# Moving one half of a recurrent layer earlier and reordering what follows the attention

## The chip, the cores and the metric

The kernel runs on all 8 cores of one Trainium2 chip, each core working for itself on its own share of the rows. The metric is the device time, in microseconds (us), of the slowest core from one launch. A core has five engines with instruction streams of their own, each strictly in order: TensorE (PE, matrix products and transposes into the PSUM banks, weights loaded by PEld), VectorE (DVE), ScalarE (ACT), GpSimd (POOL) and SyncE (SP, which here issues the DMAs). They wait for each other by semaphores.

## The reference, cut to what matters

Two layers work on tokens of shape 4 x 1024 x 128. Both halves of a layer read the same normalised rows.

```python
x  = L0_attn_tokens                                  # (4, 1024, 128)
xn = _layernorm(x)
x  = x + attention(xn) + rwkv_ffn(xn)                # layer 0: 8 heads of 64, causal, gated
xn = _layernorm(x)
x  = x + delta_rule(xn) + binarised_ffn(xn)          # layer 1

# delta_rule: 4 heads of 32; q, k, v = silu(4-tap causal conv(xn @ W_in)), q and k normalised;
# a, b, o = sigmoid gates of xn @ W_ctrl + b_ctrl (a scaled into 0.01..0.99)
def step(state, inp):
    qt, kt, vt, at, bt, ot = inp
    old   = einsum('bhvk,bhk->bhv', state, kt)
    erase = einsum('bhv,bhk->bhvk', old, kt)
    write = einsum('bhv,bhk->bhvk', vt, kt)
    state = at * (state - bt * erase) + bt * write   # 32 x 32 for each head
    read  = _rmsnorm(einsum('bhvk,bhk->bhv', state, qt))
    out   = ot * (read @ W_out + b_out) * ramp

# binarised_ffn: out = gelu(x @ bw1.T + b1) @ bw2.T + b2, with bw = mean|w| * sign(w)
```

## The kernel before

Two cores share a batch; each writes 512 rows. Every core runs the same program over 1024 rows, 8 tiles of 128: a core that owns a first half gets 512 rows of padding ahead of it. Layer 1 works on two halves of 512 tokens: half 0 (s=0), of which only the final state matters, and half 1 (s=1), whose rows are written out.

**Layer 0's attention** is a pipeline over 34 slots: slot p makes the scores of one tile and one pair of heads (32 such units), and the exponentials, the turning of the weights (Pbuf to PT, L1525) and the product with V (L1562) of the units before. At the end of a tile, VectorE makes the scales gsb of its 8 heads (L2160), TensorE turns them (`turn_scales`, L1580), VectorE scales the output (OT, shown as xT_OT, L2169) and `attention_out` projects it (L1596), whereupon VectorE adds the result to X (L2148). Each slot p also calls `extras(2p)` and `extras(2p+1)`: other work in small portions. A table FRONT says at which k of these the portions of half 0's layer 1 run, SOLVE_ROWS says it for the rows of its solve:

```python
"keys": {53: 1}, "kk": {54: 0, 55: 1, 56: 2, 57: 3}, "solve": 58}
SOLVE_ROWS = {59: (1, 2, 3), 60: (4, 5, 6), 61: (7, 8), 62: (9, 10), 63: (11,), 64: (12, 13), 65: (14, 15)}
```

**Layer 1 of one half** goes as follows, with the names that the rows use. Front: moments, xn, turning (`f_xn`), products with W_in and the convolution (for half 1 both at once, as 4 taps for each of k, v, q: `l_conv(1)`, `(2)`, `(0)`, L1184), clamp and silu (ce L1855, cy L1849), gates (ctl), norm of the keys (ss, rt, rn), turned keys (`f_keys`), and products of keys with keys (`f_kk`, L1289), whose decayed form is Lc (L1932). Solve: 32 x 32 triangular systems in the sub-blocks of 32 tokens, two by two; Dc (L2055) and Lt prepare it, 15 rows of back substitution (`solve_rows`: terms L2067 and a reduction L2071) do the half-size systems, `solve_turn` lays the inverses out (Dt L2082 to Zc), `solve_spread` copies them into the diagonal blocks of Tx (L2096). Join: Y = Zc Bx and ZY = Yc Tx on TensorE (`b_y`, `b_zy`, L1300), then Zc (L1949) and Tx (L1939) on VectorE (`b_join`). W = Tx Rv (`b_w`), copied to Wv; `b_ab` (L1357) and `b_maps` (Yc L1973, Ac, then copies into the tile Ax, shown as Qp, L1980 on VectorE and L891 on ScalarE) give each sub-block's map of the state. States: for 16 sub-blocks one product (`b_state`, L1374) on TensorE and one addition (St, L1988) on VectorE, each waiting for the other; half 1's first starts from half 0's last. Read-out, half 1 only: Px (spread by ScalarE, L783), P times W (`b_pw`, L1300 Wv,Qp), Mo turned (L1347), its products with the states (`b_ms`, L1388), rd, its norm rdn, turned (L1400), times W_out (L1408), gated, and added to acc (res, L2034), in the parts that READS names.

The feed-forward block of half 1 is `f_hidden` (L1210) and `b_ffn_out` (L1254). GpSimd prepares operands: Bm, gam_b, laX, decI, Rv, Kd, ogr and others (L551).

Nothing plans the order: each engine's function `after_attention` (and the code after VectorE's slot loop) is a written list. Semaphores are counted by name; the lists of PSUM banks (`hidden_bank`, `out_bank` and others) and the `reader` names in `turn_scales` and `attention_out` say whose reading frees a bank.

## Time and profile before

| | |
|---|---|
| median of 3 runs | 343.03 us (342.25 to 343.34) |
| profiled execution | 342.76 us |
| its span, slowest core (all cores) | 340.6 us (337.4 to 340.6) |
| PE busy | 271.2 us, 80% |
| PEld busy | 189.8 us, 56% |
| DVE busy | 205.7 us, 60% |
| ACT busy | 135.5 us, 40% |
| POOL busy | 67.8 us, 20% |
| chain that ended last | PE 61%, DVE 22%, ACT 10%, issue 4% |

All rows are of the core with the longest span. The span has two regimes. Up to 232 us, attention: TensorE is busy nearly all the time. Behind it, 106 us of layer 1's second half with the end of its first: there TensorE and VectorE take turns, and the granted clock of TensorE (two levels, 2.4 GHz and 1.2 GHz; a figure between is a mean over a stretch) falls several times.

### The profile page before, as it was taken

To read this page: it belongs to the slowest core of one execution; us is meant where nothing else is said; L and a number is where in the kernel's file an instruction comes from. 1 tells how busy PE (TensorE), PEld (TensorE's weight loads), DVE (VectorE), ACT (ScalarE), POOL (GpSimd) and SP (SyncE) were. 2 spreads that over 40 slices of the span, in tenths; PEclk is the share of its full clock that TensorE was granted. 3 is DMA by queue.
4 is the path that set the end of the run, shared out by engine and by line. 5 is a ranking of instruction groups with operands and counts; after the bars stand their busy time and mean duration, and the time that the engine had idled before them with its cause. 6 is when DMAs were issued, how large, how long until landed. Compare 5 with 4: busy or idle time off the path is not lost.

```text
span 340.6 us, 6585 instructions; the slowest of 8 cores (337.4 to 340.6 us)
## 1 busy us (share of the span) xinstructions
PE 271.2 (80%) x2599; PEld 189.8 (56%) x2599; DVE 205.7 (60%) x467; ACT 135.5 (40%) x314; POOL 67.8 (20%) x70
## 2 busy tenths in 40 slices
PE   0398879979499999899999999761987968887852
PEld 0245555455355476575776777551574834877831
DVE  2525544664835466577884669968467779452443
ACT  1223431524335364657844455341153362334010
POOL 2200120001972000055513000501051181010000
PEclk9999765959969999999999999977696989997965
DMA  5841000000000000000000000000000000000001
GB/s 120 183 122 64 2 1 0 2 0 0 2 0 0 2 1 3 2 0 2 0 2 3 3 2 3 0 2 0 0 0 4 1 2 0 2 2 2 2 2 31
DMA packets 9549, 4.83 MB, mean 14 GB/s; under 512 B 5168, under 2 KB 9136, under 8 KB 9520
## 3 DMA queue, kind: packets, MB, share of 16 engines
q1 hardware_dynamic: 9520, 4.42, 5.2%
q8 instruction: 21, 0.34, 0.4%
q14 instruction: 8, 0.07, 0.1%
HBM read 4.15 MB, written 0.26 MB: 13 GB/s over the span
## 4 chain that ended last, share of the span: by engine, by line
PE 61%; DVE 22%; ACT 10%; issue 4%; DMA 1%; POOL 0%; SPq 0%; DVEq 0%; ACTq 0%
PE ps_all L1562 10%; PE ps_all L1542 10%; PE ps_all L1525 9%; PE ps_all L1130 5%; PE ps_all L1300 4%; DVE terms L2067 2%; PE ps_all L1596 2%; PE ps_all L1184 2%; PE ps_all L1374 2%; ACT PT L989 2%; DVE nb L2177 2%; PE ps_all L1580 2%; ACT ce L774 2%; DVE gsb L2160 2%; DVE Tt L2071 2%
## 5 line engine op out<-in xcount | busy, mean ns | idle before, releaser
L2177 DVE TENSOR_REDUCE nb<-ps_all 128x1 f32<-128x128 f32 (+7 forms) x64 | 45.3, 750 | 22.6 <-PE ps_all L1549 22.4
L1562 PE MATMUL ps_all<-PT,V 128*64 128x128 f32 x576 | 40.5, 286 | 9.6 <-ACT PT L989 9.4
L1525 PE MATMUL ps_all<-ident,Pbuf 128*128 128x128 f32 x288 | 47.4, 295 | 0.9 <-ACT Pbuf L998 0.9
L2049 DVE COPY PT<-ps_all 128x384 f32<-128x384 f32 (+3 forms) x48 | 25.2, 554 | 37.8 <-PE ps_all L1525 37.4
L998 ACT ACTIVATE Pbuf<-ps_all,nb 128x128 f32<-128x128 f32 (+7 forms) x64 | 46.8, 743 | 1.2 <-DVE nb L2177 1.2
L989 ACT ACTIVATE PT<-ps_all 128x384 f32<-128x384 f32 (+3 forms) x48 | 21.9, 489 | 57.7 <-PE ps_all L1525 57.5
L1562 PEld LDWEIGHTS ps_all<-PT,V 128*64 128x64 f32 x576 | 32.8, 142 | 16.7 <-issue 15.7
L1542 PE MATMUL ps_all<-K,Qp 64*128 64x512 f32 (+3 forms) x192 | 41.6, 539 | 0.1
L1525 PEld LDWEIGHTS ps_all<-ident,Pbuf 128*128 128x128 f32 x288 | 33.6, 149 | 7.6 <-issue 4.6
L1542 PEld LDWEIGHTS ps_all<-K,Qp 64*128 64x128 f32 x192 | 16.7, 195 | 16.5 <-issue 15.4
L1184 PE MATMUL ps_all<-x1T_last,taps 128*128 128x512 f32 x24 | 16.3, 820 | 2.3 <-DVE Lc L1932 0.9
L774 ACT ACTIVATE ce<-ce 128x512 f32<-128x512 f32 x15 | 9.5, 631 | 16.9 <-DVE ce L1855 16.6
L1374 PEld LDWEIGHTS ps_all<-St,Qp 128*128 128x128 f32 x64 | 10.5, 199 | 9.7 <-DVE St L1988 6.1
L1988 DVE TENSOR_TENSOR St<-ps_all,Bc 128x32 f32<-128x32 f32 x32 | 6.0, 188 | 16.1 <-PE ps_all L1374 15.9
L1580 PE MATMUL ps_all<-ident,gsb 128*128 128x128 f32 x32 | 6.8, 349 | 11.1 <-DVE gsb L2160 11.1
L1006 ACT ACTIVATE Rn<-ps_all 128x512 f32<-128x512 f32 x8 | 4.8, 598 | 26.5 <-PE ps_all L1580 26.5
L2067 DVE TENSOR_TENSOR terms<-Tt,Lt 128x2 f32<-128x2 f32 (+14 forms) x30 | 14.7, 492 | 0.6
L1374 PE MATMUL ps_all<-St,Qp 128*128 128x32 f32 x64 | 12.0, 271 | 3.8 <-DVE St L1988 2.9
L510 POOL TENSOR_TENSOR ce<-cy 128x512 f32<-128x512 f32 x2 | 2.1, 1040 | 57.1 <-ACT cy L709 57.1
L998 ACT ACTIVATION_READ_ACCUMULATOR Pbuf<-ps_all,nb 128x1 f32 x64 | 13.4, 210 | 0.0
L2041 DVE COPY K<-ps_all 128x512 f32<-128x512 f32 x8 | 5.5, 691 | 12.3 <-PE ps_all L1130 12.3
L1549 PEld LDWEIGHTS ps_all<-causal,identb 128*128 128x128 bf16 x64 | 3.7, 98 | 15.8 <-issue 15.3
(259 smaller groups left out, 480.1 us busy)
## 6 DMA issues: line engine op xcount, KB each, us to landing
taps<-taps_dram SPq DMA_DIRECT2D x1, 768.0 KB, 4.6
X<-in_L_attn_tokens_dram SPq DMA_DIRECT2D x2, 256.0 KB, 3.9
hT<-in_L_ffn_w_dram SPq DMA_DIRECT2D x2, 256.0 KB, 5.7
kqT<-in_L_attn_wv_dram SPq DMA_DIRECT2D x1, 256.0 KB, 4.7
wq_sb<-in_L_attn_wq_dram SPq DMA_DIRECT2D x1, 256.0 KB, 4.8
wk_sb<-in_L_attn_wk_dram SPq DMA_DIRECT2D x1, 256.0 KB, 6.1
wo_sb<-in_L_attn_wo_dram SPq DMA_DIRECT2D x1, 256.0 KB, 6.6
Tt<-unit_dram SPq DMA_DIRECT2D x1, 256.0 KB, 8.6
```

The costliest lines, as they stand in the source:

```text
L774: ins = act.activation(out, src, func, **kw)
L989: act.activation(turned_weights(p, 1)[:, first * P:last * P], turn_bank(part)[:, 0:(last - first) * P], ACT.Copy).then_inc(S("PTb_copied"), 1)
L998: act.activation(weights_of(p, hh)[:, 0:W], heads_banks(p, hh)[:, 0:W], ACT.Exp, bias=nb[:, u:u + 1], accum_out=rs[:, u:u + 1]).then_inc(S ...
L1130: pe.matmul(bank(at + c), weights[:, 2 * pair:2 * pair + 2, :].rearrange("p h e -> p (h e)"), TT[:, half * HALF:(half + 1) * HALF], start= ...
L1184: ins = pe.matmul(bank(qkv_bank(1, i)), taps[:, i, k, :], x1T_last[:, k:k + CH * P], start=(k == 0), stop=(k == 3))
L1374: pe.matmul(state_bank(s), Ax[:, n % NB, n // NB, :], St[:, state_before(s, n), :], start=True, stop=True).then_inc(S(f"AS{n}_done"), 1)
L1525: ins = pe.transpose(turn_bank(part)[:, (j - first) * P:(j - first + 1) * P], weights_of(p, hh)[:, j * P:(j + 1) * P], ident[:, :])
L1542: pe.matmul(heads_banks(p, hh)[:, c * 512:c * 512 + w], Qp[r, tile, pair, :], K[r, pair, c * 512:c * 512 + w], start=True, stop=False)
L1562: ins = pe.matmul(bank(5)[64 * hh:64 * hh + 64, pair * P:(pair + 1) * P], V[:, j, (2 * pair + hh) * E:(2 * pair + hh + 1) * E], turned_wei ...
L2049: v.tensor_copy(turned_weights(p, 0)[:, first * P:last * P], turn_bank(part)[:, 0:(last - first) * P]).then_inc(S("PTa_copied"), 1)
L2067: v.tensor_tensor(part, Tt[:, 0:i, :, 0:i].rearrange("p c b j -> p b c j"), Lt[:, 0:i, :, i].rearrange("p j b -> p b j").unsqueeze(2).to_b ...
L2177: v.tensor_reduce(nb[:, u:u + 1], heads_banks(p, hh)[:, 0:W], AX.X, ALU.max, negate=True).then_inc(S("max_ready"), 1)
```

## The change

Half 0's front runs one to four steps of k earlier in the attention slots, mostly two (one slot); its solve ends in slot 32, and its turn, spread and the first half of its Y product join the last slots. Behind the attention, TensorE finishes half 0's join ahead of half 1's front; half 0's W and maps come ahead of half 1's key products; its 16 states are mixed with half 1's convolution, gates, hidden layer and feed-forward output on TensorE, and with the rows of half 1's solve on VectorE. Half 1's join, W and P times W are then single blocks. The 16th state of half 1, which nothing reads, is left out. Reads are in three parts (2, 1 and 1 tiles) instead of two. The copies of half 0's W go from ScalarE to VectorE. On GpSimd some operations get an explicit wait or move back: `merge_below(1)` (Bm) waits for Lt, `decay_diagonal(1)` (decI) for Dt, ogr comes later. The feed-forward output and the bias are added to X in the other order.

```diff
-        FRONT = {"stats": 35, "xn": 36, "turn": 37, "x1T": 37, "qkv": {1: 39, 0: 40, 2: 41}, "tap": 41,
...
-                 "keys": {53: 1}, "kk": {54: 0, 55: 1, 56: 2, 57: 3}, "solve": 58}
-        SOLVE_ROWS = {59: (1, 2, 3), 60: (4, 5, 6), 61: (7, 8), 62: (9, 10), 63: (11,), 64: (12, 13), 65: (14, 15)}
-        READS = [(1, 0, 2), (1, 2, CH)]
+        FRONT = {"stats": 35, "xn": 36, "turn": 37, "x1T": 37, "qkv": {1: 38, 2: 39},
...
+                 "keys": {51: 1}, "kk": {52: 0, 53: 1, 54: 2, 55: 3}, "solve": 56}
+        SOLVE_ROWS = {57: (1, 2, 3), 58: (4, 5, 6), 59: (7, 8), 60: (9, 10), 61: (11, 12), 62: (13,), 64: (14, 15)}
+        READS = [(1, 0, 2), (1, 2, 3), (1, 3, CH)]
 # GpSimd
+            g.wait_ge(S("conv1_done"), count("conv1_done", 1))
             g.memset(St[:, :, :], 0.0).then_inc(S("back_zero"), 1)
...
+            g.wait_ge(S("Lt_ready"), count("Lt_ready", 1))
             merge_below(1, 1)
             last_keys(1, 1)
+            g.wait_ge(S("Dt_ready"), count("Dt_ready", 1))
             decay_diagonal(1, 1)
+            last_out_gates(1)
 # TensorE: readers of banks in turn_scales and attention_out
-                    reader = ("qkv1_ready", "tok1_copied", "", "Lc_ready")[tile - 4]
+                    reader = ("qkv2_ready", "dec_ready", "Lc_ready", "Lc_ready")[tile - 4]
...
-                    reader = ("qkv2_ready", "gam_ready")[tile - 4]
+                    reader = ("ctl0_raw", "tok2_copied")[tile - 4]
 # TensorE: slot loop and after_attention
+                if p == NP + 1:
+                    b_y(0, (0,))
                 if out_of(p) is not None:
                     attention_out(out_of(p))
...
+                b_y(0, (1,))
+                b_zy(0)
                 f_xn(1)
...
+                for k in range(4):
+                    l_conv(2, (k,))
+                    b_state(0, k)
+                for k in range(4):
+                    l_conv(0, (k,))
+                    b_state(0, 4 + k)
...
-                for n in range(CH * NB):
+                b_pw(1)
+                for n in range(CH * NB - 1):
                     b_state(1, n)
-                    if n < GH // 2:
-                        b_pw(1, (2 * n, 2 * n + 1))
 # VectorE: slot loop, then the list behind it
+                if k == 64:
+                    solve_turn(0)
+                    solve_spread(0, (0, 1))
+                if k == 65:
+                    solve_spread(0, (2, 3))
...
-            solve_end(0)
+            b_join(0)
             l_clamp(1)
...
-            b_join(0, (0,))
+            b_w(0, (1,))
             f_norm(1)
-            b_join(0, (1,))
+            b_maps(0, 0)
             f_kk(1, 1)
             solve_start(1, 1)
-            solve_rows(1, range(1, 9))
+            solve_rows(1, (1, 2, 3))
+            b_state(0, (0,))
+            solve_rows(1, (4, 5))
+            b_state(0, (1,))
```

The order on TensorE at the end of the attention, before: the last turns of the weights (Pbuf), the turning of the last scales (gsb), the product with V, the last projection (wo_sb), and half 1's front (xn, taps).

```order
L1562 MATMUL ps_all<-PT,V 64x128 x16
L1525 MATMUL ps_all<-ident,Pbuf 128x128 x8
L1580 MATMUL ps_all<-ident,gsb 128x128 x4
L1525 MATMUL ps_all<-ident,Pbuf 128x128 x8
L1562 MATMUL ps_all<-PT,V 64x128 x16
L1596 MATMUL ps_all<-wo_sb,xT_OT 128x128 x4
L1163 MATMUL ps_all<-ident,xn 128x128 x4
L1184 MATMUL ps_all<-x1T_last,taps 128x512 x4
```

The same place in the changed kernel:

```order
L1537 MATMUL ps_all<-ident,Pbuf 128x128 x16
L1589 MATMUL ps_all<-ident,gsb 128x128 x4
L1574 MATMUL ps_all<-PT,V 64x128 x16
L1305 MATMUL ps_all<-Zc,Bx 128x128 x5
L1305 MATMUL ps_all<-Zc,Bx 128x96
L1305 MATMUL ps_all<-Zc,Bx 128x64
L1305 MATMUL ps_all<-Zc,Bx 128x32
L1605 MATMUL ps_all<-wo_sb,xT_OT 128x128 x4
L1305 MATMUL ps_all<-Zc,Bx 128x128 x5
L1305 MATMUL ps_all<-Zc,Bx 128x96
L1305 MATMUL ps_all<-Zc,Bx 128x64
L1305 MATMUL ps_all<-Zc,Bx 128x32
```

The scales are turned behind both turns of the weights; half of Y (the four rows of Zc,Bx) stands ahead of the last projection, and the other half, with all of ZY behind it, ahead of half 1's xn.

VectorE in half 1's solve, before, from its 11th row (terms 11x11) to the 14th:

```order
L2067 TENSOR_TENSOR terms<-Tt,Lt 128x2x11x11
L2071 TENSOR_REDUCE Tt<-terms 128x2x11
L1973 TENSOR_TENSOR Yc<-decI,ps_all 128x512
L1975 STREAM_TRANSPOSE Ac<-Yc 128x512
L1980 COPY Qp<-Ac 32x16x32 x2
L2067 TENSOR_TENSOR terms<-Tt,Lt 128x2x12x12
L2071 TENSOR_REDUCE Tt<-terms 128x2x12
L1988 TENSOR_TENSOR St<-ps_all,Bc 128x32
L2067 TENSOR_TENSOR terms<-Tt,Lt 128x2x13x13
L2071 TENSOR_REDUCE Tt<-terms 128x2x13
L1988 TENSOR_TENSOR St<-ps_all,Bc 128x32
L2067 TENSOR_TENSOR terms<-Tt,Lt 128x2x14x14
```

And in the changed kernel from the 7th row to the 10th, with half 0's states (St) between:

```order
L2088 TENSOR_TENSOR terms<-Tt,Lt 128x2x7x7
L2092 TENSOR_REDUCE Tt<-terms 128x2x7
L2009 TENSOR_TENSOR St<-ps_all,Bc 128x32
L1868 TENSOR_SCALAR ce<-ps_all 128x512
L2088 TENSOR_TENSOR terms<-Tt,Lt 128x2x8x8
L2092 TENSOR_REDUCE Tt<-terms 128x2x8
L2009 TENSOR_TENSOR St<-ps_all,Bc 128x32
L2088 TENSOR_TENSOR terms<-Tt,Lt 128x2x9x9
L2092 TENSOR_REDUCE Tt<-terms 128x2x9
L2009 TENSOR_TENSOR St<-ps_all,Bc 128x32
L2088 TENSOR_TENSOR terms<-Tt,Lt 128x2x10x10
L2092 TENSOR_REDUCE Tt<-terms 128x2x10
```

Before, the first state stands behind the 12th row; now a state stands behind each row or two from the third row on, and the maps (Yc, Ac, Qp) are ahead of the solve.

TensorE's final states (St,Qp), before, with the last products of P times W (Wv,Qp):

```order
L1300 MATMUL ps_all<-Wv,Qp 128x128 x2
L1374 MATMUL ps_all<-St,Qp 128x32
L1300 MATMUL ps_all<-Wv,Qp 128x128
L1300 MATMUL ps_all<-Wv,Qp 128x64
L1374 MATMUL ps_all<-St,Qp 128x32 x4
L1347 MATMUL ps_all<-ident,Mo 128x128 x4
L1374 MATMUL ps_all<-St,Qp 128x32
L1388 MATMUL ps_all<-St,MoT 32x32 x16
L1374 MATMUL ps_all<-St,Qp 128x32
L1388 MATMUL ps_all<-St,MoT 32x32 x16
L1374 MATMUL ps_all<-St,Qp 128x32 x2
L1388 MATMUL ps_all<-St,MoT 32x32 x16
```

And in the changed kernel, where all of Wv,Qp stands ahead:

```order
L1305 MATMUL ps_all<-Wv,Qp 128x64
L1379 MATMUL ps_all<-St,Qp 128x32 x4
L1352 MATMUL ps_all<-ident,Mo 128x128 x4
L1379 MATMUL ps_all<-St,Qp 128x32 x2
L1393 MATMUL ps_all<-St,MoT 32x32 x16
L1379 MATMUL ps_all<-St,Qp 128x32 x2
L1393 MATMUL ps_all<-St,MoT 32x32 x16
L1379 MATMUL ps_all<-St,Qp 128x32 x4
L1393 MATMUL ps_all<-St,MoT 32x32 x16
L1379 MATMUL ps_all<-St,Qp 128x32
L1407 MATMUL ps_all<-ident,rdn 128x128 x2
L1379 MATMUL ps_all<-St,Qp 128x32
```

The turning of Mo moves from behind the 12th state to behind the fourth, and three of the four products with MoT and the first part's output come between the states.

## Rows read from the trace of the kernel before

**Rows 1.** Busy time by stretch: us, engines (instructions), granted clock, DMA share, GB/s.

```profile
232.10:244.80 12.70, 7.36 (x14) 3.51 (x15) 7.55 (x25) 1.10 (x4) 1.59 (x2) 0.60 0.00 0
244.80:262.70 17.90, 14.61 (x214) 11.88 (x213) 13.01 (x26) 8.07 (x17) 5.64 (x5) 0.85 0.01 2
262.70:286.50 23.80, 19.25 (x206) 12.20 (x204) 19.00 (x46) 11.67 (x18) 10.32 (x9) 0.90 0.00 1
286.50:313.30 26.80, 21.94 (x403) 20.49 (x404) 13.72 (x41) 9.61 (x18) 1.05 (x1) 0.94 0.01 2
313.30:338.40 25.10, 15.76 (x223) 13.33 (x221) 10.79 (x40) 2.21 (x8) 0.00 (x0) 0.74 0.02 7
```

**Rows 2.** TensorE's timeline: start, us, engine, line, operation, out<-in, count [idle before, releaser].

```profile
229.12 1.16 PE L1596 MATMUL ps_all<-wo_sb,xT_OT 128*128 128x128 f32 x8 [0.84 <-DVE xT_OT L2169]
236.76 1.12 PE L1163 MATMUL ps_all<-ident,xn 128*128 128x128 f32 x4 [6.48 <-DVE xn L1805]
238.56 6.17 PE L1184 MATMUL ps_all<-x1T_last,taps 128*128 128x512 f32 x8 [0.69 <-ACT x1T_last L774]
...
245.50 3.65 PE L1300 MATMUL ps_all<-Zc,Bx 128*128 128x128 f32 x32
...
282.44 1.10 PE L1184 MATMUL ps_all<-x1T_last,taps 128*128 128x512 f32 x2 [0.73 <-ACT hT L774]
...
303.22 1.28 PE L1289 MATMUL ps_all<-kqT 32*32 32x32 f32 x128 [0.73 <-ACT kqT L774]
...
320.91 0.41 PE L1374 MATMUL ps_all<-St,Qp 128*128 128x32 f32 x2 [0.28 <-DVE St L1988]
```

**Rows 3.** VectorE's timeline, end of the attention.

```profile
228.37 0.69 DVE L2169 TENSOR_TENSOR xT_OT<-ps_all,Rn 128x512 f32<-128x512 f32 x1 [2.67 <-PE ps_all L1562]
228.98 0.84 DVE L2067 TENSOR_TENSOR terms<-Tt,Lt 128x392 f32<-128x392 f32 x1
...
232.07 0.29 DVE L2148 TENSOR_TENSOR X<-X,ps_all 128x128 f32<-128x128 f32 x1
```

**Rows 4.** VectorE's timeline, half 1 from its key norm to its spread.

```profile
252.22 1.45 DVE L1939 COPY Tx<-Zc 32x256 f32<-32x256 f32 x4
253.71 1.12 DVE L1876 TENSOR_TENSOR rt<-rn 128x16 f32<-128x16 f32 x1
...
259.72 1.54 DVE L2055 TENSOR_SCALAR Dc<-Lc,masks 128x256 f32<-128x256 f32 x1
...
280.13 0.19 DVE L1988 TENSOR_TENSOR St<-ps_all,Bc 128x32 f32<-128x32 f32 x1 [2.21 <-PE ps_all L1374]
...
284.21 0.70 DVE L2082 STREAM_TRANSPOSE Dt<-Tt 128x512 f32<-128x512 f32 x1
...
286.49 0.83 DVE L2096 COPY Tx<-Tc 32x512 f32<-32x512 f32 x2
```

**Rows 5.** Groups by line, VectorE behind the attention: count | busy us, mean ns | idle before.

```profile
L2067 DVE TENSOR_TENSOR terms<-Tt,Lt 128x2 f32<-128x2 f32 (+14 forms) x15 | 7.5, 498 | 0.3
...
L2071 DVE TENSOR_REDUCE Tt<-terms 128x30 f32<-128x450 f32 (+14 forms) x16 | 5.5, 345 | 0.6
```

**Rows 6.** VectorE's waits behind the attention: us in total, times, longest us.

```profile
DVE St L1988 <- PE ps_all L1374: 15.9, 20, 2.2
```

**Rows 7.** ScalarE's timeline, half 1's Px, copy of Bc and Ax.

```profile
305.27 2.54 ACT L783 ACTIVATE Qp<-Pc_last 32x512 f32<-32x512 f32 x4 [1.66 <-DVE Pc_last L1919]
...
311.36 0.60 ACT L774 ACTIVATE Bc<-ps_all 128x512 f32<-128x512 f32 x1 [2.92 <-DVE Yc L1973]
312.04 1.27 ACT L891 ACTIVATE Qp<-Ac 32x512 f32<-32x512 f32 x2
```

**Rows 8.** GpSimd's timeline, half 1's Bm.

```profile
259.77 1.26 POOL L551 TENSOR_TENSOR Bm<-Lc,masks 128x512 f32<-128x512 f32 x1 [4.97 <-DVE Lc L1932]
```

**Rows 9.** VectorE's timeline, the last read and the last addition.

```profile
331.85 0.41 DVE L1996 TENSOR_TENSOR rd<-ps_all,Ov 128x256 f32<-128x256 f32 x1
...
337.93 0.42 DVE L2034 TENSOR_TENSOR res<-acc,rdn 128x256 f32<-128x256 f32 x1
```

## What the change will do, predicted before it ran

> **What bounds the kernel now.** I read first the busy time by stretch behind the attention [rows 1]: 106.3 us in five stretches, cut where VectorE adds the last tile to X, clamps half 1's keys, starts half 1's solve, has laid out its inverses, and where ScalarE has finished half 1's Ax. In none is an engine full: TensorE is busy 7.4 of 12.7, 14.6 of 17.9, 19.3 of 23.8, 21.9 of 26.8 and 15.8 of 25.1 us. So this part is bound by a chain that passes between engines, and the granted clock (0.60 of full in the first stretch, 0.74 in the last) makes TensorE's share of it longer. Then I read TensorE's timeline [rows 2] for what it waits for: 6.48 us for half 1's xn, after which the eight products of the convolution take 6.17 us, while two such products at 2.4 GHz later take 1.10. VectorE's timeline [rows 3, 4] shows what stands ahead of each such release, and its waits [rows 6] give the handovers of the states: 15.9 us in 20 waits, mean 0.8.
>
> The span is 340.6 us, and 2.16 us lie around it (342.76 profiled). That execution is 0.27 under the median of 343.03; I sum against 342.76 and add 0.27 at the end.
>
> **In the attention loop: 0.** The same instructions run in other slots. Half 0's portions meet new bank readers (five names in the two reader lists); a bank that is read late costs up to about a pair of ScalarE copies, 1.27 [rows 7], each. I take none, since each portion moves together with its reader; both bounds go to a rival below.
>
> **To the clamp of half 1's keys: -3.0.** Ahead of the last scaling (OT) VectorE gets rows 14 and 15, 3.09 together (228.98 to 232.07), Dt to Zc, 2.28 (284.21 to 286.49), and half the spread, 0.83: 6.2 [rows 3, 4]. It loses rows 11 to 13 there, each between the mean of 0.84 (0.498 + 0.345) [rows 5] and 1.55 (half of 3.09): I take 1.2, so 3.6. The other 2.6 fit its wait of 2.67 ahead of OT [rows 3], so OT stays at 228.4 to 229.1. TensorE has half of Y ahead of the last projection: 1.83, half of 3.65 [rows 2], from Zc at about 227.6 to 229.45. The projection's 1.16 then ends at 230.6 instead of 230.28, and X is added at once, not at 232.07 behind rows 14 and 15: 1.4 earlier, and xn could be turned at 235.3. But TensorE first has the other half of Y and all of ZY, 3 x 1.83 = 5.5, until 236.1: 0.65 earlier than 236.76. In return it does not idle for 6.48 us, and I take 2.4 GHz from there: the turn of xn 0.6 instead of 1.12 (half of it, an estimate), the convolution 4 x 1.10 = 4.4 instead of 6.17. 0.65 + 0.5 + 1.8 = 3.0. At the least, with the clock low, 0.65; at the most 4.4, if TensorE is done when xn is.
>
> **From there to the solve: -2.6.** Half of the join leaves the chain ahead of half 1's rt: copies of 1.45 and a subtraction like one of 0.41 [rows 4, 9]; a copy of W on VectorE (as OT, 0.69) takes its place: -1.2. rt took 1.12 for 128x16, while a larger addition takes 0.19; Dc took 1.54, while an operation on 128x256 takes 0.41 [rows 4, 9]. GpSimd's Bm ran beside Dc [rows 4, 8], and now waits for Lt, behind Dc. That gives -0.9 and -1.1. Half 0's maps now stand ahead of the keys on TensorE and of Lc on VectorE: 128 small products, as those of 1.28 [rows 2], partly beside VectorE's work: +0.6. Bounds: 0, if GpSimd only meets other operations, and -4.0, if the maps are hidden.
>
> A rule of the Trainium skill (SBUF — State Buffer, Who interferes with whom) says that VectorE and GpSimd share a pair of ports, that an operation of VectorE with two inputs in SBUF contends with a GpSimd operation that reads there, and that the holder of the pair blocks the other. The pair Dc and Bm agrees with it. It speaks for the gain here and against the next stretch, where it makes rival 4.
>
> **The solve: 0.** VectorE has 12.4 us of rows (7.5 + 5.5 less half 0's last reduction, about 0.6) [rows 5], 14 states of 0.19, three 128x512 operations of about 0.7 and the 2.28: 19.5, against 19.0 busy before. TensorE: 19.25 busy before [rows 1], less W (3.65) and the maps (1.3), plus nine more states of 0.41 and two pieces of the feed-forward output (32 products, 1.83): 19.8. Both gain half a microsecond in a stretch of 23.8 with some 4.5 of waits, the longest for a state 2.21 [rows 4]. Now each state has a row of the solve beside it, but each also holds the rows queued behind it on VectorE. Without waits -4.0; with 14 waits at the mean of 0.8, 11.2 instead of 4.5, +6.7. I take 0, between them.
>
> **From Zc to Ax: -2.8.** In a row on TensorE: last state and token turn 1.0, two feed-forward pieces 1.83, waits about 0.7, Y 3.65, ZY 3.65, keys 0.6, W 3.65, their products 1.28 [rows 2]: 16.3; two ScalarE copies between, 1.2. Then on ScalarE the last copy of W 0.6, Px 2.54, Bc 0.60, Ax 1.27 [rows 7]: 5.0. That is 22.5, and I add 1.5 for one fall of the clock, as the convolution lost 1.8: 24.0 against 26.8. The states that stood between these products before are gone. Bounds: 22.5 and 26.8.
>
> **From Ax to the end: -4.3.** P times W is one block of 3.65, of which 1.9 lies beside Bc and Ax: 1.8 remains. 15 states of 0.41 + 0.28 = 0.69 [rows 2]: 10.35, as the additions and waits repeat alike. The turn of Mo and the first part's norm and output between the states hold up some: 2.0. From the last read to the last addition it was 6.5 for two tiles (331.85 to 338.35) [rows 9]; now it is one tile, but the second part's norm stands ahead: 6.6, between 5.0 and 8.0. Sum 20.8 against 25.1. What was a whole round for the first part ahead of the second now lies among the states.
>
> Sum: -3.0 - 2.6 + 0 - 2.8 - 4.3 = -12.7; 342.76 - 12.7 + 0.27 = 330.3.
>
> **The rivals.**
> 1. The clock. If TensorE is granted 1.2 GHz through half 1's convolution and half of the solve, the first 2.3 of gain go (0.5 + 1.8), and two further convolutions cost 2 x 1.8 more, other products 1.0: 330.3 + 6.9 = 337.2. For it: 0.60 in the stretch where this falls now, and the handovers of the states leave TensorE idle in small pieces. Against it: 0.90 and 0.94 in the two stretches that already have such handovers [rows 1].
> 2. The moved front does not fit the slots. Five readers at 1.27 each: +6.4, so 336.7. For it: the loop waits in order, so a late bank stops all slots behind it. Against it: nothing that the moved portions need comes later than before.
> 3. Slower. The states hold VectorE's rows, and the rows hold TensorE's taps: the place is the solve, the price 14 times the mean wait w, less the 4.5 of waits that are there. At w = 1.3 the whole gain of 12.7 is used up with a microsecond over; at 1.4 it is 19.6 - 4.5 = 15.1, so 345.4. For it: the longest wait was 2.21. Against it: the mean over 20 was 0.8, where TensorE's pieces between states were longer (Y, ZY). With w from 1.16 to 1.3 no change can be told.
> 4. The shared ports. If each of the 10.32 us of GpSimd's work in the solve [rows 1] stopped VectorE, its 19.5 would be 29.8, 6.0 over the stretch, and Dc's 1.1 would stay: 337.4. The rule named above would have it so where both read SBUF. Against it: VectorE was busy 19.0 beside the same 10.32.
> 5. Better: no waits in the solve (-4.0), no fall of the clock (-1.5), the tail at 5.0 (-1.6): 323.2.
>
> **How the numbers follow.** The forecast holds 0.54, with an own range from 325 (the solve and the tail both at their lower ends) to 334 (half of the solve's upper end). Rivals: clock 0.16, loop 0.10, ports 0.07, better 0.04, no change 0.04, slower 0.05. What a measurement of this kernel can tell from no change is about 0.3%, 1.0 us. The range is 322 to 338: it takes in the better case and the three of 336.7 to 337.4, and leaves out no change and slower, and tails of the others. Faster 0.91, same 0.04, slower 0.05.
>
> **What would show it.** Right: X's last addition 1 to 2 us earlier; no idle of several us ahead of xn on TensorE, and the convolution under 5 us; rt and Dc under 0.5; the solve within 22 to 26 us with waits for the states below 0.8 each; from Ax to the last addition about 21 us, with 0.69 from state to state. Wrong: later slots in the attention, a granted clock under 0.8 in the solve, waits of 1.2 and more at most states, or operations of VectorE stretched beside GpSimd's. A tail of 8 us or more behind the last state would show that the third part costs what the second saved.

## The result, and the profile after

The changed kernel takes 336.38 us (median of 4, 335.85 to 338.12) against 343.14 for the kernel before on the same chip: ratio 0.9822, 95% interval 0.9801 to 0.9843. It is 6.1 us faster, where 12.7 were forecast; 330.3 was too low by 6, and 336.4 lies in the range of 322 to 338 but near its upper end. The profiled execution took 335.85 us with spans of 330.2 to 334.1. TensorE is busy 270.1 us (81%) and VectorE 207.4 (62%), nearly as before: what changed is the time spent waiting. In some executions of any of these kernels the cores of one die run some per cent longer at a lower granted clock; those are left out of the times and ratios below.

The same five stretches as in [rows 1], of core 0, the slowest: us, then busy time (and instructions) of PE, PEld, DVE, ACT and POOL, granted clock, DMA share, GB/s:

```profile
233.10:243.30 10.20, 9.52 (x62) 7.35 (x62) 6.06 (x26) 1.48 (x5) 0.00 (x0) 1.00 0.00 0
243.30:262.70 19.40, 11.73 (x308) 9.00 (x308) 12.21 (x23) 7.69 (x15) 5.92 (x6) 0.85 0.01 2
262.70:286.60 23.90, 19.17 (x85) 11.89 (x83) 20.51 (x52) 12.30 (x18) 10.53 (x9) 0.90 0.00 1
286.60:309.80 23.20, 20.38 (x395) 19.78 (x396) 12.32 (x31) 7.68 (x15) 2.73 (x3) 0.93 0.01 2
309.80:332.10 22.30, 15.43 (x191) 12.22 (x190) 11.63 (x49) 2.80 (x11) 0.00 (x0) 0.62 0.04 11
```

One core is not enough here, since the cores leave the attention up to 6 us apart. So I read the same marks from VectorE's timeline of all eight cores, and took the median of each stretch (us):

| stretch | before | after | change | forecast |
|---|---|---|---|---|
| start to X's last addition | 230.1 | 230.3 | +0.2 | -1.4 |
| to the clamp of half 1's keys | 12.7 | 10.2 | -2.5 | -1.6 |
| to the first row of half 1's solve | 17.9 | 19.6 | +1.7 | -2.6 |
| to Zc | 23.7 | 23.9 | +0.2 | 0 |
| to the end of Ax on VectorE | 26.5 | 23.1 | -3.4 | -2.8 |
| to the last addition | 25.4 | 22.6 | -2.8 | -4.3 |

Two stretches carry the miss: the one ahead of the solve (4.3 short) and the last (1.5 short). X's addition is 1.6 late against the forecast, which the next stretch partly makes up.

TensorE around the end of the attention and ahead of the solve (start, us, engine, line, operation, out<-in, count, idle before and its releaser; L1305 answers to L1300 of [rows 2], L1605 to L1596, L1192 to L1184):

```profile
221.87 1.22 PE L1537 MATMUL ps_all<-ident,Pbuf 128*128 128x128 f32 x8 [0.78 <-DVE PT L2070]
...
223.80 1.97 PE L1574 MATMUL ps_all<-PT,V 128*64 128x128 f32 x32
228.61 2.59 PE L1305 MATMUL ps_all<-Zc,Bx 128*128 128x128 f32 x16 [2.85 <-DVE Zc L2109]
231.02 2.05 PE L1605 MATMUL ps_all<-wo_sb,xT_OT 128*128 128x128 f32 x8
...
238.27 0.64 PE L1172 MATMUL ps_all<-ident,xn 128*128 128x128 f32 x4
239.59 3.70 PE L1192 MATMUL ps_all<-x1T_last,taps 128*128 128x512 f32 x8 [0.69 <-ACT x1T_last L781]
...
250.29 1.12 PE L1227 MATMUL ps_all<-laG,masks 128*128 128x512 f32 x2 [1.04 <-POOL laG L551]
251.35 1.37 PE L1362 MATMUL ps_all<-Wv,Kd 32*32 32x64 f32 x117
254.58 0.33 PE L1362 MATMUL ps_all<-Wv,Kd 32*32 32x64 f32 x11 [1.85 <-issue]
254.84 0.66 PE L1276 MATMUL ps_all<-ident,qk_n 128*128 128x128 f32 x4
256.22 1.19 PE L1294 MATMUL ps_all<-kqT 32*32 32x32 f32 x111 [0.73 <-issue]
259.59 0.37 PE L1294 MATMUL ps_all<-kqT 32*32 32x32 f32 x17 [2.17 <-issue]
260.89 2.05 PE L1192 MATMUL ps_all<-x1T_last,taps 128*128 128x512 f32 x2 [0.94 <-DVE Lc L1945]
```

The kernel before had this row where the scales are turned:

```profile
223.36 1.11 PE L1580 MATMUL ps_all<-ident,gsb 128*128 128x128 f32 x4 [3.71 <-DVE gsb L2160]
```

Four things are to be seen. The wait of 3.71 us for the scales is gone, as both turns of the weights now stand ahead of them: on all eight cores the product with V ends 9.9 us behind the last scores, where it was 13.3 or more before. But VectorE starts OT only 3.4 us behind that product (0.1 before, on all cores), since Dt to Zc and half the spread stand ahead of it, so OT comes no earlier: at 226.3 by the median, 226.4 before. Then the clock: the product with V ends at 225.8, TensorE idles 2.85 us for Zc, and behind that wait Y's half takes 2.59 and the projection 2.05, where [rows 2] has 1.16; the granted clock over 228.6 to 233.1 is 0.62. The convolution then runs at full clock, 3.70 instead of 6.17. And ahead of the solve TensorE stands still for 1.85 us inside half 0's map products (L1362) and for 2.17 us inside the key products (L1294). "issue" means that it waited for nothing the profile shows; there is no semaphore inside either block. All eight cores show both gaps (1.55 to 1.88 and 2.17 to 2.56 us); before, that place had only the 0.73 ahead of the key products.

VectorE, with the four operations of GpSimd that matter (POOL), from OT to half 1's spread:

```profile
229.20 0.69 DVE L2195 TENSOR_TENSOR xT_OT<-ps_all,Rn 128x512 f32<-128x512 f32 x1
...
233.11 0.29 DVE L2174 TENSOR_TENSOR X<-X,ps_all 128x128 f32<-128x128 f32 x1 [2.33 <-PE ps_all L1605]
...
244.88 1.16 DVE L1839 TENSOR_SCALAR ctl<-ctl 128x544 f32<-128x544 f32 x1
...
250.80 0.17 DVE L1889 TENSOR_TENSOR rt<-rn 128x16 f32<-128x16 f32 x1
...
260.78 0.44 DVE L2076 TENSOR_SCALAR Dc<-Lc,masks 128x256 f32<-128x256 f32 x1
...
263.07 0.94 DVE L2088 TENSOR_TENSOR terms<-Tt,Lt 128x8 f32<-128x8 f32 x1
...
283.17 1.35 DVE L2106 TENSOR_SCALAR Tc<-Dt,masks 128x256 f32<-128x256 f32 x1
284.44 1.44 DVE L2107 TENSOR_SCALAR Tc<-Dt,masks 128x256 f32<-128x256 f32 x1
...
288.69 1.70 DVE L2117 COPY Tx<-Tc 32x512 f32<-32x512 f32 x4
```

```profile
244.66 1.08 POOL L551 TENSOR_TENSOR decI<-dec,masks 128x512 f32<-128x512 f32 x1
...
262.73 1.26 POOL L551 TENSOR_TENSOR Bm<-Lc,masks 128x512 f32<-128x512 f32 x1 [8.33 <-DVE Lt L2081]
...
283.21 1.07 POOL L551 TENSOR_TENSOR decI<-dec,masks 128x512 f32<-128x512 f32 x1 [2.39 <-DVE Dt L2103]
284.24 1.41 POOL L551 TENSOR_TENSOR ogr<-sg,ramp 128x512 f32<-128x512 f32 x1
```

The kernel before had these two rows where the gates and the second row of the solve are made:

```profile
246.32 0.44 DVE L1826 TENSOR_SCALAR ctl<-ctl 128x544 f32<-128x544 f32 x1
...
263.12 0.17 DVE L2067 TENSOR_TENSOR terms<-Tt,Lt 128x8 f32<-128x8 f32 x1
```

rt is down from 1.12 [rows 4] to 0.17 and Dc from 1.54 to 0.44, as forecast. But the long operations only changed places: the gates' ctl takes 1.16 beside half 0's decI (0.44 before), ss (L1903) 0.92 for 0.51, and the terms of the second row 0.94 beside Bm (0.17 before), on all eight cores. That is 1.9 us of the 2.05 won. In the solve Tc's two operations take 2.8 us besides; GpSimd's decI for half 1, which now waits for Dt, starts in the same moment.

The last stretch by the clock (columns as above), and one state ahead of and behind the fall:

```profile
311.50:315.00 3.50, 2.36 (x17) 1.87 (x16) 2.11 (x8) 0.57 (x1) 0.00 (x0) 1.00 0.00 0
315.00:325.00 10.00, 8.14 (x127) 6.85 (x128) 4.71 (x20) 0.82 (x4) 0.00 (x0) 0.50 0.02 3
```

```profile
313.51 0.41 PE L1379 MATMUL ps_all<-St,Qp 128*128 128x32 f32 x2 [0.28 <-DVE St L2009]
...
318.48 0.64 PE L1379 MATMUL ps_all<-St,Qp 128*128 128x32 f32 x2 [0.28 <-DVE St L2009]
```

The state's 0.41 + 0.28 becomes 0.64 + 0.28 from 315 on, at 1.2 GHz.

### The profile page after: what moved, and what is told of

It is laid out like the page before. It is cut to its first block, busy times and chain, and to the rows that moved or that the text cites. A ratio compares the mean times of both kernels' runs of the same rounds, so it can differ in the third digit from the quotient of the medians.

```text
span 334.1 us, 6607 instructions; the slowest of 8 cores (330.2 to 334.1 us)
## 1 busy us (share of the span) xinstructions
PE 270.1 (81%) x2597; PEld 189.8 (57%) x2597; DVE 207.4 (62%) x478; ACT 135.3 (40%) x315; POOL 68.3 (20%) x70
## 4 chain that ended last, share of the span: by engine, by line
PE 60%; DVE 22%; ACT 9%; issue 5%; DMA 2%; POOL 1%; SPq 0%; ACTq 0%; DVEq 0%
PE ps_all L1554 8%; PE ps_all L1574 8%; PE ps_all L1537 7%; PE ps_all L1305 6%; PE ps_all L1139 5%; PE ps_all L1192 4%; PE ps_all L1605 3%; DVE nb L2203 3%; PE ps_all L1379 2%; ACT Pbuf L1005 2%; ACT PT L996 2%; DVE terms L2088 2%; DVE gsb L2186 2%; PE ps_all L1091 2%; DMA X<-in_L_attn_tokens_dram 2%
## 5 line engine op out<-in xcount | busy, mean ns | idle before, releaser
L1574 PE MATMUL ps_all<-PT,V 128*64 128x128 f32 x576 | 40.4, 286 | 10.2 <-ACT PT L996 9.9
L1537 PE MATMUL ps_all<-ident,Pbuf 128*128 128x128 f32 x288 | 46.7, 291 | 2.2 <-ACT Pbuf L1005 1.4
L996 ACT ACTIVATE PT<-ps_all 128x384 f32<-128x384 f32 (+3 forms) x48 | 21.9, 488 | 59.3 <-PE ps_all L1537 59.2
L1537 PEld LDWEIGHTS ps_all<-ident,Pbuf 128*128 128x128 f32 x288 | 32.6, 146 | 9.3 <-issue 5.0
L1379 PEld LDWEIGHTS ps_all<-St,Qp 128*128 128x128 f32 x62 | 13.0, 244 | 11.5 <-DVE St L2009 7.8
L1192 PE MATMUL ps_all<-x1T_last,taps 128*128 128x512 f32 x24 | 15.3, 748 | 1.6 <-DVE Lc L1945 0.9
L1379 PE MATMUL ps_all<-St,Qp 128*128 128x32 f32 x62 | 13.5, 304 | 2.3 <-DVE St L2009 2.3
L2009 DVE TENSOR_TENSOR St<-ps_all,Bc 128x32 f32<-128x32 f32 x31 | 5.9, 190 | 12.5 <-PE ps_all L1379 11.8
L1005 ACT ACTIVATION_READ_ACCUMULATOR Pbuf<-ps_all,nb 128x1 f32 x64 | 13.3, 208 | 0.0
L1605 PE MATMUL ps_all<-wo_sb,xT_OT 128*128 128x128 f32 x64 | 11.1, 331 | 0.7 <-DVE eg L1725 0.7
```

The lines of the kernel that those rows point to most:

```text
L996: act.activation(turned_weights(p, 1)[:, first * P:last * P], turn_bank(part)[:, 0:(last - first) * P], ACT.Copy).then_inc(S("PTb_copied"), 1)
L1005: act.activation(weights_of(p, hh)[:, 0:W], heads_banks(p, hh)[:, 0:W], ACT.Exp, bias=nb[:, u:u + 1], accum_out=rs[:, u:u + 1]).then_inc(S ...
L1192: ins = pe.matmul(bank(qkv_bank(1, i)), taps[:, i, k, :], x1T_last[:, k:k + CH * P], start=(k == 0), stop=(k == 3))
L1379: pe.matmul(state_bank(s), Ax[:, n % NB, n // NB, :], St[:, state_before(s, n), :], start=True, stop=True).then_inc(S(f"AS{n}_done"), 1)
L1537: ins = pe.transpose(turn_bank(part)[:, (j - first) * P:(j - first + 1) * P], weights_of(p, hh)[:, j * P:(j + 1) * P], ident[:, :])
L1574: ins = pe.matmul(bank(5)[64 * hh:64 * hh + 64, pair * P:(pair + 1) * P], V[:, j, (2 * pair + hh) * E:(2 * pair + hh + 1) * E], turned_wei ...
```

## The experiments

All start from the changed kernel; ratios are to the kernel before, run on the same chip, and stand against 0.9822.

**Map products behind the keys.** TensorE's `b_ab(0, 0)` goes behind two taps, VectorE's maps behind the fifth row:

```diff
-                b_ab(0, 0)
                 f_keys(1, (1,))
                 f_kk(1, range(H1))
+                l_conv(2, (0, 1))
+                b_ab(0, 0)
```

> The changed kernel with the map products of half 0 (128 small matmul records) moved from ahead of the key products (another 128) to behind the first two taps of the convolution of v; the states then start after all four taps, and VectorE makes the maps behind its fifth row of the solve. Theory (instruction supply): in the changed kernel TensorE stands still for 1.85 us inside the map products and for 2.17 us inside the key products, in places where no instruction waits for anything, because two runs of small products back to back use up its instructions faster than the next block arrives; apart, both gaps go or shrink below 0.8 together, Lc comes about 5 us earlier (4 of gaps, 1.4 of products) and the clock no longer falls ahead of the taps; the states start later, which gives back 2 to 3. Forecast 333 to 334 (changed kernel 336.4). Rival: the gaps belong to the products themselves (banks, operands) and stay as long where these now stand; then 336 to 338.

338.30 us, 0.9894 (0.9864 to 0.9925): slower. By the medians Lc came 3.1 us earlier after the clamp (13.9 for 17.0), but the solve took 29.3 instead of 23.9, since the states started later. Of the two gaps one was left: on five cores in the key products (2.1 to 2.4), on three in the maps (0.3 to 0.9). So the gap does not belong to the key products. Neither time forecast held: the cost of late states was sized at 2 to 3 and was 5.4.

**A spacer ahead of each block.** Two added products of 128x512 ahead of the maps and two ahead of the keys:

```diff
+                spacer()
                 b_ab(0, 0)
+                spacer()
                 f_keys(1, (1,))
```

> The changed kernel with work added at the disputed place: two more products of the convolution's kind (128x128 by 128x512, 1.1 us each at 2.4 GHz, to a bank nobody reads then) ahead of half 0's map products and two between these and the key products, 4.4 us of TensorE's time in all. Theory (instruction supply): TensorE stands still there for 1.85 and 2.17 us because two blocks of instructions are used up in 1.4 us each while the next is still on its way; the long products give it the time, both gaps go, and the added 4.4 us cost 0 to 1: ratio 0.982 to 0.985. Rival: the gaps are the products' own and stay; then 4.4 us are added to the chain: 0.993 to 0.995.

337.52 us, 0.9878 (0.9852 to 0.9905). Of the 4.4 us added about 1.9 show. TensorE's timeline of the slowest core:

```profile
253.32 0.34 PE L1362 MATMUL ps_all<-Wv,Kd 32*32 32x64 f32 x15 [0.18 <-issue]
...
256.75 1.06 PE L1294 MATMUL ps_all<-kqT 32*32 32x32 f32 x103 [0.73 <-issue]
260.07 0.39 PE L1294 MATMUL ps_all<-kqT 32*32 32x32 f32 x25 [2.26 <-issue]
```

On this core the first gap is gone (on the others it is at most 0.5), and the second is not; it stays on seven of eight cores (2.26 to 2.54). It moved: 103 records of the key products ahead of it instead of 111, with 8 records of spacers added. The gap thus sits at a place of the instruction stream, not of the block.

**A spacer inside the key products**, four products of 128x256 behind three quarters of them:

```diff
+                            if s and not x and (g, q, h) == (CH - 2, NB - 1, heads[-1]):
+                                for k in range(4):
+                                    pe.matmul(bank(7)[:, 256:512], taps[:, 0, k, :], x1T_last[:, k:k + 256], start=True, stop=True)
```

> The changed kernel with four added products (128x128 by 128x256, about 2 us of TensorE's time at 2.4 GHz, to columns nobody reads) inside the key products, behind three quarters of them, some 30 records ahead of the place where TensorE stands still for 2.2 us. A spacer ahead of the whole key block left that gap as it was (2.26). Theory A (the block of instructions is asked for only when TensorE comes near it, about 2.5 us ahead of its use): now the spacer runs during that time, the gap shrinks below 0.8, and the added 2 us cost nothing: ratio 0.981 to 0.984. Theory B (the block is asked for at the gap itself, whatever runs ahead): the gap stays at 2.2 and the time grows by 2: 0.987 to 0.990.

338.52 us, 0.9887 (0.9865 to 0.9908), B's number, but the trace shows A's gap. Slowest core:

```profile
254.41 0.33 PE L1365 MATMUL ps_all<-Wv,Kd 32*32 32x64 f32 x11 [1.86 <-issue]
...
256.06 1.08 PE L1297 MATMUL ps_all<-kqT 32*32 32x32 f32 x94 [0.73 <-issue]
257.07 3.43 PE L1296 MATMUL ps_all<-x1T_last,taps 128*128 128x256 f32 x8
260.43 0.46 PE L1297 MATMUL ps_all<-kqT 32*32 32x32 f32 x34
```

No idle time is left there; the spacer, mostly at 1.2 GHz, took 3.4 us in the gap's place, and Lc came 0.8 later by the medians. The time grew by more than that (2.2): by the medians 0.5 more lies in the solve and 0.8 between Zc and Ax, and what caused these is not settled.

In all of these runs the trace has a packet of a DMA queue of the kind "instruction" a short way ahead of the gap: in the changed kernel at 251.9 and 257.2, the gaps ending at 254.58 and 259.59; with the spacers at 250.6 and 257.6, ending at 253.32 and 260.07. On the eight cores of the changed kernel each gap ends 2.3 to 3.0 us behind its packet. The packets are of 16 KB, and 5194 records of TensorE come with 21 of them, 247 to one. Two long products ahead of the maps hid the first gap and four inside the keys the second; two ahead of the keys did not. That the gaps are a wait for instructions is the reading that fits all of it, but it is argued and not shown; what sets the moment of the request was not found. The Trainium skill (Runtime: NRT & Kernel Launch, Instruction fetch mechanics) describes instruction memory that is refilled in blocks of 256 instructions while the present one runs, with the crossing mostly hidden. Here, where 128 small records pass in 1.4 us, it was not: 4.0 us on the chain.

**Map products ahead of the gate sums**, in a wait that is there, with W in one block:

```diff
-                b_w(0, 0, (0,))
+                b_w(0, 0)
                 f_tokens(1, (1,))
-                b_w(0, 0, (1,))
-                f_gam(1)
                 b_ab(0, 0)
+                f_gam(1)
```

> The changed kernel with half 0's W as one block behind half 1's gates, both of its copies early on VectorE, and the map products ahead of the gate sums instead of behind, where TensorE waits 1.0 us for GpSimd anyway. No work is added or dropped. Theory (instruction supply): the two runs of small products no longer stand back to back, the first gap falls into a wait that is there, and keys, Lc and the solve come 2.5 us earlier or more: ratio 0.972 to 0.976. Rival: the second gap grows by what the first loses, since the next blocks of instructions are asked for at the same distance, and W's second half delays the key tokens: 0.980 to 0.984.

334.06 us, 0.9768 (0.9740 to 0.9796): 1.8 us better. Clamp to Lc took 14.5 instead of 17.0; the first gap is gone on all cores, the second stays at 2.16 to 2.70; the solve gave back 0.9.

**GpSimd behind Zc:**

```diff
-            g.wait_ge(S("Dt_ready"), count("Dt_ready", 1))
+            g.wait_ge(S("Z_ready"), count("Z_ready", 1))
             decay_diagonal(1, 1)
```

> The changed kernel with one wait of GpSimd changed: decI of half 1 (and ogr and the bias behind it) waits for Zc instead of Dt, so GpSimd is idle while VectorE lays the inverses out. Theory (contention): the two operations of Tc took 1.35 and 1.44 us beside GpSimd's decI and ogr, 0.44 and 0.43 in half 0's solve with GpSimd idle; now they take 0.45 each, the stretch to Zc is 1.9 us shorter, and at most 0.5 is lost in the copies of the spread that then stand beside GpSimd: about 335.0. Rival: the contention moves to the spread's four copies (1.70) and to the additions behind them, which grow by as much: 336 to 337.

333.34 us, 0.9740 (0.9725 to 0.9754): 2.8 us better. VectorE of the slowest core:

```profile
282.90 0.44 DVE L2106 TENSOR_SCALAR Tc<-Dt,masks 128x256 f32<-128x256 f32 x1
283.26 0.44 DVE L2107 TENSOR_SCALAR Tc<-Dt,masks 128x256 f32<-128x256 f32 x1
...
286.18 4.18 DVE L2117 COPY Tx<-Tc 32x512 f32<-32x512 f32 x4
```

Both sides were right in part: Tc is back at 0.44, and the contention moved to the spread, 4.18 instead of 1.70. But TensorE needs Tx only for ZY, behind feed-forward and Y, so the longer spread cost nothing: by the medians the solve took 21.9 instead of 23.9 and Zc to Ax 22.1 instead of 23.1. This is the rule of shared ports that the prediction weighed (the Trainium skill, SBUF — State Buffer, Who interferes with whom), whose list of operations that can take the pair has copies and this kind of TENSOR_SCALAR; the trace agrees, 0.44 alone and 1.35 to 1.44 beside GpSimd. Tc and Dc belong to that list, as they read one tile, and not to the two-input case that the prediction named.

**The last scaling first.** OT ahead of half 0's layout, both halves of Y behind the projection:

```diff
-                if k == 64:
+                if k == 65:
                     solve_turn(0)
-                    solve_spread(0, (0, 1))
-                if k == 65:
-                    solve_spread(0, (2, 3))
+                if k == 66:
+                    solve_spread(0, range(NB))
```

> The changed kernel with the last scaling of the attention (OT) ahead of half 0's layout of the inverses on VectorE, the spread behind X's last addition, and both halves of Y behind the last projection on TensorE. Theory: in the changed kernel the product with V ends at 225.8 but OT stands behind 6.2 us of half 0's solve until 229.2; TensorE idles 2.85 us, its clock falls, and Y's half (2.59) and the projection (2.05) take half as long again. Now OT starts at about 226.2, the projection takes 1.2 at full clock, X is added at about 229.2 instead of 233.1, and xn is turned 1.5 to 2 us earlier, behind Y and ZY: 334.5 to 335. Rival: TensorE waits for Zc at 229 all the same and Y, ZY end as late as before, or the clock falls at another place: no change, 336 to 337.

333.89 us, 0.9751 (0.9735 to 0.9767): 2.4 us better. Slowest core:

```profile
226.10 1.16 PE L1605 MATMUL ps_all<-wo_sb,xT_OT 128*128 128x128 f32 x8 [1.17 <-DVE xT_OT L2192]
228.38 5.36 PE L1305 MATMUL ps_all<-Zc,Bx 128*128 128x128 f32 x32 [1.12 <-DVE Zc L2107]
```

The projection takes 1.16 again and X is complete at 224.9 by the median, 5.4 earlier. Only 1.7 of it reach the clamp, as Y now runs at the low clock (5.36 for 3.65) and xn stands behind Y and ZY on TensorE. From there to the solve it takes 16.1 instead of 19.6, for the first gap is gone on all eight cores and the second is down to 0.6 to 1.1 on six. On the slowest core, which sets the time, the second gap is whole (2.68).

**GpSimd's clearing early**, `conv1_done` not waited for:

> The changed kernel with one added wait taken back: GpSimd clears the states once X is complete, as before, and not only after half 1's first convolution. Theory: in the changed kernel the clearing and half 0's decI stand at 244.2 to 245.7, beside the gates (ctl 1.16 us, 0.44 before), and the second of GpSimd's gate products ends so late that TensorE waits 1.0 us for it; cleared early, both go and the solve starts about 1 us earlier, while one small operation of the moments takes 0.9 longer, which is hidden since TensorE is behind: 1.0 to 1.5 less than the changed kernel, ratio 0.978 to 0.979. Rival: the gates wait for ScalarE's sigmoids anyway and the stall of instructions takes what is won: no change against the changed kernel, 0.982.

336.30 us, 0.9825 (0.9806 to 0.9844): no change, the rival. The gates' 1.16 fell to 0.44, but on the slowest core TensorE's wait for GpSimd stayed (0.88 for 1.04), for the gates wait for ScalarE. On four of the eight cores the first gap was gone, though TensorE's list is the same, and by the medians the stretch to the solve took 18.0 instead of 19.6; the slowest core kept both gaps.

**P times W mixed into the states**, and then **also the feed-forward output in the wait for Ax**:

```diff
-                b_ffn_out(1, 0)
                 b_state(0, 13)
...
                 b_ab(1, 1)
-                b_pw(1)
-                for n in range(CH * NB - 1):
+                for g in range(CH):
+                    b_ffn_out(1, g)
+                for n in range(CH * NB - 1):
                     b_state(1, n)
+                    if n < GH // 2:
+                        b_pw(1, (2 * n, 2 * n + 1))
```

> The changed kernel with the 16 products of P times W put back between the first eight states of half 1, two behind each, as before; Mo is turned behind the ninth state, the first part's reading moves back by about three states. Theory (clock): in the changed kernel the block costs 1.7 us beyond Ax and then leaves TensorE half idle, so that the granted clock falls after the fifth state and a state takes 0.92 us instead of 0.69; mixed, eight states run at 0.69 with the products beside them, and the last state comes 3 to 4 us earlier; the later reading gives back about 1: 333.5 to 334.5. Rival: the order of the reading matters more; the tail behind the last state grows from 7 to 10 us or more and the total is 336 to 337.5.

> The changed kernel with two things of its end as before: all four pieces of the feed-forward output stand behind half 1's map products, where TensorE otherwise waits for Ax, and P times W is mixed with the first eight states (that alone was slower: TensorE waited 2.83 us for Ax, its clock fell and stayed low). Theory (what fills the wait for Ax decides): with 4.5 us of products in that wait the clock stays up, a state takes 0.69 with the products of P times W beside it, and the 3.4 us of feed-forward ahead of Y are gone; ratio 0.970 to 0.975 (changed kernel 0.982, P times W mixed alone 0.990). Rival: pieces behind the maps delay the first state by as much as they save ahead of Y, and the later reading costs 1.5: ratio 0.98 to 0.985.

Mixed alone: 338.48 and 339.39 us on a chip whose kernel before took 342.36, about 0.990 and so slower than the changed kernel, as far as two executions tell. With the feed-forward: 332.41 us, 0.9713 (0.9692 to 0.9734), 3.7 us better. The first two rows are the first kernel's, the next fence the second's:

```profile
308.52 0.63 PE L1379 MATMUL ps_all<-St,Qp 128*128 128x32 f32 x2 [2.83 <-ACT Qp L898]
308.97 1.20 PE L1305 MATMUL ps_all<-Wv,Qp 128*128 128x128 f32 x4
```

```profile
304.87 3.84 PE L1262 MATMUL ps_all<-w2T,hT 128*128 128x128 f32 x32
308.55 0.31 PE L1380 MATMUL ps_all<-St,Qp 128*128 128x32 f32 x2
308.69 0.69 PE L1306 MATMUL ps_all<-Wv,Qp 128*128 128x128 f32 x4
```

In the first kernel the clock fell in the wait of 2.83 us for Ax (0.50 over 308 to 316), and each piece of P times W took 1.20. With products in that wait it stayed up (1.00 over 308 to 316), and eight states passed, 0.69 from one to the next, with P times W beside them. From Zc to Ax it took 21.1 instead of 23.1, the states 12.8 instead of 15.6, the tail 8.5 instead of 7.0.

**A filler behind the states**, to hold the clock:

```diff
+                    if 3 <= n <= 12:
+                        pe.matmul(bank(3)[:, 0:64], ident[:, :], Wv[:, 0, :], start=True, stop=True)
```

> The changed kernel with ten more products (128x128 by 128x64, to a bank nobody reads) on TensorE, one behind each of half 1's states 4 to 13, where TensorE waits 0.28 us for VectorE. Work is only added. Theory (clock): from the fifth state on a state takes 0.92 us at 1.2 GHz where it took 0.69; the added products keep TensorE busy, the clock stays up, and the ten states take 1.5 to 2 us less: ratio 0.976 to 0.978 (changed kernel 0.982). Rival: the clock is not what lengthens the states, or the filler does not hold it; then each filler of 0.15 to 0.3 us partly delays the next state: ratio 0.982 to 0.987.

337.73 us, 0.9871 (0.9850 to 0.9893), 1.7 us slower: the theory that a filler would hold the clock fell.

```profile
316.00:326.00 10.00, 9.73 (x139) 8.84 (x138) 5.33 (x22) 1.40 (x4) 0.00 (x0) 0.61 0.01 3
```

The clock was 0.61 over these ten states' time all the same. That the clock lengthens the states is shown by their rows at either level; that this filler could prevent it is not.

**Two reading parts instead of three:**

```diff
-        READS = [(1, 0, 2), (1, 2, 3), (1, 3, CH)]
+        READS = [(1, 0, 2), (1, 2, CH)]
```

> The changed kernel with the reading of half 1's last two tiles as one part again (two parts in all, as before); its states, their order and the first part stay. In the changed kernel 7.1 us lie between the last state and the last addition, in which VectorE makes the second part's sums and norm ahead of the third's. Theory (the forecast's): one part of two tiles takes about as long as the second's rest and the third together, 6.4 to 7.0 us: no change, ratio 0.980 to 0.984. Rival: the third part is worth its split, since only one tile's read, turn and product stand behind the last state; undone, 1 us or more is lost: 0.985 or more.

338.17 us, 0.9890 (0.9866 to 0.9915): 2.3 us lost, the rival. From the last state to the last addition it took 7.6 instead of 7.0, and the last store is 0.9 longer; the remaining 0.8 was not placed. The DMA rows (issue, KB each, us to landing), of this kernel and, below, of the changed one:

```profile
out_dram<-res SPq DMA_DIRECT2D x2, 128.0 KB, 2.4
```

```profile
out_dram<-res SPq DMA_DIRECT2D x2, 64.0 KB, 1.5
```

**Together.** GpSimd behind Zc with the scaling first; these two with the late feed-forward; and those three with the early maps:

> The two experiments that won, in one kernel: GpSimd's decI of half 1 waits for Zc, and the last scaling of the attention is ahead of half 0's layout. Theory: they save at different places (2.7 and 2.4 us against the changed kernel by the ratios 0.974 and 0.975), so the savings add: ratio 0.966 to 0.968. Rival: the earlier start is eaten by the wait of TensorE for instructions, which then grows: 0.972.

> Three edits that each won, together: GpSimd's decI behind Zc, the last scaling of the attention ahead of half 0's layout, and the feed-forward output in the wait for Ax with P times W mixed into the states. Theory: they act at different places and add (against the changed kernel 0.008, 0.007 and 0.011): ratio 0.955 to 0.958. Rival: they share a bound (the states of half 0 hold the join of half 1) and the sum falls short: 0.961 to 0.966.

> The three edits together with the map products ahead of the gate sums. Theory: if the gap of instructions ahead of the solve is worth 2.5 us, this is as much below the three alone: ratio 0.947 to 0.951. Rival: the gap only moves, and this equals the three alone within 0.002.

331.95 us, 0.9680 (0.9607 to 0.9753), an interval that holds both the sum of the two and the rival's 0.972; 328.27 us, 0.9613 (0.9577 to 0.9650); 329.77 us, 0.9647 (0.9623 to 0.9670). The three together beat both kernels; by the ratio they are 13 us under the one before. Of the 0.026 that the single gains add up to, 0.021 came. The early maps add nothing to them: clamp to Lc took 14.5 against 13.5, for with X earlier the first gap was already gone on six of eight cores.

## Why the prediction was wrong, point by point

- **Attention loop, 0:** the moved front held up nothing (the last scores end at 213.0 by the median in both kernels, so rival 2 did not come). That OT kept its time within 0.1 is luck all the same: the term missed that the product with V ends 3.4 us sooner behind the scores, and the next one that VectorE's list then holds OT for 3.4. The last scaling first, above, took that time back.
- **To the clamp, -3.0:** -2.3. The step that failed was the end of the projection at 230.6, 0.3 later than before. The sum let TensorE run at full clock behind the wait for Zc, which was 2.85 long. The clock fell behind it, Y's half and the projection took 4.6 instead of 3.0, and X came 1.6 late. TensorE's full clock on the convolution, the larger term, came and was better than sized (3.70 for 4.4). So rival 1 did not come where it was put (the convolution at 1.00, the solve at 0.90 as before); a fall of the clock came ahead of it.
- **To the solve, -2.6:** +1.7, the main miss. rt and Dc gave their 0.95 and 1.10, and the join left the chain; but ctl, ss and, in the solve, the second row gave 1.9 back, and rt's gain was not on the chain (qk_n was done at 252.1, while the turn of the keys stood behind the maps until 254.8). Above all, the step that priced the map products at +0.6 took their duration and their place, and not that two blocks of 128 small records would stand next to each other. The two gaps, 4.0 us, were in no term and in no bound. The bounds of this step were 0 and -4.0; the measured +1.7 lies outside them.
- **The solve, 0:** +0.2, as the sum of things that were not in it, so the fit is partly luck. Tc beside GpSimd cost 1.9 and the second row 0.8, the contention that rival 4 had, in two places and not all over; VectorE waited for states only 2.2 us, where 4.5 of waits were allowed.
- **Zc to Ax, -2.8:** -3.4, within its bounds (-4.3 to 0).
- **Ax to the end, -4.3:** -2.8. The mechanism was right, the states' term mis-sized: 0.69 was read right behind P times W, where the clock was still full, and taken 15 times. Here the clock fell at 315.0, the later states took 0.92 and more, and from Ax to the last state it was 15.6 instead of the 14.2 of the sum (1.8 + 10.35 + 2.0). The tail, 6.6 forecast, was 7.0 from the last state on (5.1 from the last read).
- **Slower (rival 3)** did not come: behind the attention VectorE waited 11.8 us in 16 waits for states, mean 0.74.

## What to carry to other kernels

Moving work into idle time on one engine also takes away what kept another engine's clock up, or what hid a pause in its instruction stream; both are to be looked for at the new neighbours of each moved block, not at its old place. Two runs of very small matrix products back to back on the chain cost 4.0 us here; pulling them apart removed one of the two gaps and left the other. And a wait that has nothing to do with the data (GpSimd started at Dt) can cost more than the operation if it starts a second engine beside the first. Where a piece of work sits in a wait that otherwise empties TensorE, as the feed-forward output did, it is worth leaving there. Where an engine's list holds a result that is ready, as VectorE held OT, work saved ahead of it is not seen in the time.

## What the runs showed of the hardware that was not expected

- In the changed kernel TensorE stood still 1.5 to 2.6 us inside runs of 128 small matmul records without a semaphore, at a fixed place of its instruction stream, each gap ending 2.3 to 3.0 us behind a packet of an instruction queue. With the same list, the first of them was missing on four of eight cores once GpSimd cleared its tile earlier.
- One wait of 2.83 us cost far more than itself: behind it the pieces of P times W took 1.20 us each instead of 0.69, though products followed at once (granted clock 0.50 over 308 to 316).
- Beside GpSimd, a TENSOR_TENSOR of 128x8 took 0.94 us instead of 0.17, four copies of 32x512 took 4.18 us instead of 1.70 and TENSOR_SCALAR on 128x256 1.35 to 1.44 instead of 0.44.
- The cores leave the attention up to 6 us apart in one run (227.3 to 233.1), so a single core's trace can misplace a difference of one or two us; medians of eight cores help, but the time is that of the slowest core.
